# A fused graph layer on one core: bias of two groups by TensorE, a first tile in halves, and other places for the first block's marks, squares and bias additions

**Profiler page.** One profiled execution on the slowest core, in us unless ns is written; L12 is line 12 of the kernel. 1 busy time (PEld: TensorE's weight loads), 2 busy tenths in 40 slices (PEclk: granted clock), 3 DMA queues, 4 the chain that ended last, 5 costly groups with the idle time before them and its releaser, 6 DMA issues.

```text
span 923.1 us, 6373 instructions
## 1 busy us (share of the span) xinstructions
PE 913.8 (99%) x2460; PEld 433.7 (47%) x2460; DVE 847.4 (92%) x459; ACT 815.5 (88%) x341; POOL 186.9 (20%) x84
## 2 busy tenths in 40 slices
PE   8999999999999999999999999999999999999997
PEld 4554444444444444444444444444444444455545
DVE  6889999999899989999899898989989898998974
ACT  6989988989898998989899699897989789996981
POOL 0000000083001900046000640008300091001901
PEclk9999999999999999999999999999999999999999
DMA  9999897889797898879888789887998879887500
GB/s 344 405 425 423 344 392 302 327 315 332 294 339 286 310 335 320 287 283 337 323 305 320 280 311 338 312 288 285 338 326 299 321 280 332 319 305 277 201 23 25
DMA packets 40897, 281.73 MB, mean 305 GB/s; under 512 B 2976, under 2 KB 19616, under 8 KB 25376
## 3 DMA queue, kind: packets, MB, share of 16 engines
q1 hardware_dynamic: 32368, 276.77, 80.1%
q10 hardware_dynamic: 8496, 4.52, 1.6%
HBM read 277.09 MB, written 4.19 MB: 305 GB/s over the span
## 4 chain that ended last, share of the span: by engine, by line
PE 89%; SPq 4%; DMA 2%; issue 1%; ACT 1%; DVE 1%; POOL 0%; POOLq 0%; DVEq 0%
PE accT L828 76%; PE accT L839 10%; SPq L279 2%; DMA ring<-adj_tiles 2%; SPq L276 2%; PE turned L873 1%; PE last_acc L839 1%; ACT ring L412 1%; DVE pair_mark L568 0%; ACT ring L416 0%; DVE ring L549 0%; PE turned L891 0%; DVE hid L514 0%; ACT hid L375 0%; POOL rstd L359 0%
## 5 line engine op out<-in xcount | busy, mean ns | idle before, releaser
L828 PE MATMUL accT<-ring,hid 128*128 128x512 f32 x1792 | 772.5, 592 | 2.3 <-ACT hid L375 1.3
L828 PEld LDWEIGHTS accT<-ring,hid 128*128 128x128 f32 x1792 | 339.0, 190 | 423.9 <-issue 420.8
L416 ACT ACTIVATE ring<-ring 128x4096 f32<-128x4096 f32 x121 | 435.6, 3617 | 26.6 <-DVE ring L519 23.6
L412 ACT ACTIVATE ring<-ring 128x4096 f32<-128x4096 f32 x84 | 303.1, 3609 | 44.7 <-DVE ring L549 41.6
L568 DVE SCALAR_TENSOR_TENSOR pair_mark<-ring 128x4096 bf16<-128x4096 f32 x60 | 265.1, 4418 | 27.9 <-issue 21.6
L519 DVE SCALAR_TENSOR_TENSOR ring<-ring 128x4096 f32<-128x4096 f32 (+2 forms) x57 | 183.2, 3222 | 11.2 <-DMA ring<-adj_tiles 10.8
L549 DVE TENSOR_SCALAR ring<-ring 128x4096 f32<-128x4096 f32 x84 | 190.1, 2285 | 0.7 <-DMA ring<-adj_tiles 0.7
L266 POOL TENSOR_TENSOR neg_mean<-moments,pool_const 128x8 f32<-128x8 f32 x7 | 15.1, 2156 | 690.6 <-DVE moments L616 690.6
L575 DVE TENSOR_TENSOR marks<-marks,pair_mark 128x4096 bf16<-128x4096 bf16 x60 | 137.5, 2292 | 2.0
L839 PE MATMUL accT<-ring,hid 128*128 128x512 f32 (+1 forms) x256 | 104.2, 540 | 0.0
L839 PEld LDWEIGHTS accT<-ring,hid 128*128 128x128 f32 x256 | 45.0, 191 | 35.5 <-issue 31.3
(11 more groups left out here) (66 smaller groups left out, 209.3 us busy)
## 6 DMA issues: line engine op xcount, KB each, us to landing
ring<-adj_tiles SPq DMA_DIRECT2D x121, 2048.0 KB, 7.8
ring<-adj_tiles SPq DMA_DIRECT2D x27, 512.0 KB, 13.9
x_sb<-x SPq DMA_DIRECT2D x8, 512.0 KB, 9.0
hid<-xT_tiles SPq DMA_DIRECT2D x15, 256.0 KB, 14.2
out<-norm_sb ACTq DMA_DIRECT2D x7, 512.0 KB, 8.6
ring<-adj_tiles SPq DMA_DIRECT2D x2, 256.0 KB, 4.1
hid<-xT_tiles ACTq DMA_DIRECT2D x1, 256.0 KB, 3.5
out<-norm_sb ACTq DMA_DIRECT2D x1, 256.0 KB, 2.3
```

The source lines that it names most:

```text
L412: nc.scalar.activation(ring[:, t % R, :, :], ring[:, t % R, :, :], ACT.Square).then_inc(act_squared, 1)
L416: nc.scalar.activation(ring[:, t % R, :, :], ring[:, t % R, :, :], ACT.Tanh).then_inc(filtered, 1)
L828: last = nc.tensor.matmul(accT[:, parity, a, :], hid[:, t, c * D:(c + 1) * D], ring[:, t % R, c, a * BANK:(a + 1) * BANK], start=(t == 0 a ...
```

**Timings so far.**

- median of 3 runs: 924.8 us (924.7 to 924.89)
- the profiled execution's own time: 924.88 us
- its span: 923.1 us
- TensorE busy: 913.8 us, 99%
- VectorE busy: 847.4 us, 92%
- ScalarE busy: 815.5 us, 88%
- DMA, mean rate over the span: 305 GB/s
- granted TensorE clock: 1.00

**Reference program.**

```python
sim = jnp.tanh(adj * simlar)                 # simlar is adj
filt = sim * (adj > 0)
vals, idx = jax.lax.top_k(filt, 350)         # rows with 350 entries or fewer are kept whole
new_adj = scatter of the kept values
h2 = jnp.tanh(x @ W_proj + b_proj)
feat = jax.nn.relu(new_adj @ (h2 @ W_gcn) + b_gcn)
out = layernorm(x + feat, axis=-1)
```

**Modification.** The bias of hidden groups 0 and 1 is added by TensorE, as a product of a row of ones with the bias row that opens the PSUM accumulation; VectorE adds it for groups 2 to 15 only. The first 128 rows of group 0 are loaded, multiplied and passed through tanh by themselves, the other 384 behind the first product of tile 0. All four chunks of tile 0 are loaded by halves. The warm-up is four products in place of six and three. In the first block tile 9 is squared by VectorE, the bias additions of groups 10 and 11, of 12 and 13 and of 14 and 15 stand behind tiles 9, 10 and 12 (before: 8, 9 and 11), and the marks and their additions stand behind other tiles.

```diff
@@ -16,16 +16,18 @@
 FOLD_LAG = 2
 
 
-FIRST_DVE_SQUARES = (0, 1, 2, 5, 7, 11)
+FIRST_DVE_SQUARES = (0, 1, 2, 5, 7, 9, 11)
 DVE_SQUARES = (0, 2, 4, 8, 12)
 
+PRODUCT_BIASED = 2
+
 CHUNKED = (0, 1, 2, 3, 4, 5, 6)
 
 PIECES = ((0, 4), (4, 3), (7, 1))
 
 PIECEWISE = 5
 
-WARM_UP = (6, 3)
+WARM_UP = 4
 
 ALU = mybir.AluOpType
 ACT = mybir.ActivationFunctionType
@@ -134,15 +137,20 @@
         proj_loaded = sem("proj_loaded")
         gcn_loaded = sem("gcn_loaded")
         ident_loaded = sem("ident_loaded")
+        bias_row_loaded = sem("bias_row_loaded")
+
+        first_x_loaded = sem("first_x_loaded")
+        first_product = sem("first_product")
+        first_rows = sem("first_rows")
         xT_loaded = [sem(f"xT_loaded{q}") for q in range(NT)]
-        chunk_loaded = [sem(f"chunk_loaded{n}") for n in range(len(CHUNKED) * TC)]
+        chunk_loaded = {(t, c): sem(f"chunk_loaded{t}_{c}") for t in CHUNKED[1:] for c in range(TC)}
         tile_loaded = [sem(f"tile_loaded{s}") for s in range(R)]
         constants_set = sem("constants_set")
         hidden_product = sem("hidden_product")
         hidden_biased = sem("hidden_biased")
         hidden_ready = sem("hidden_ready")
         chunk_squared = sem("chunk_squared")
-        halves_loaded = [sem(f"half_loaded{a}") for a in range(BANKS)]
+        halves_loaded = [sem(f"half_loaded{n}") for n in range(TC * BANKS)]
         half_squared = sem("half_squared")
         half_filtered = sem("half_filtered")
         act_chunk_squared = sem("act_chunk_squared")
@@ -205,18 +213,15 @@
         CHUNK_SQUARES = [t for t in CHUNKED if t not in FIRST_DVE_SQUARES]
 
 
-        HIDDEN_FIRST = (0,)
         HIDDEN_AFTER = {0: (2,), 1: (3,), 2: (4, 5), 3: (6, 7), 4: (8, 9), 5: (10, 11), 6: (12, 13), 7: (14, 15)}
 
-        FINISHED_BEHIND = {1: (2, 1), 4: (5, 1), 5: (6, 2), 7: (8, 2), 8: (10, 2), 9: (12, 2), 11: (14, 2)}
+        FINISHED_BEHIND = {1: (2, 1), 4: (5, 1), 5: (6, 2), 7: (8, 2), 9: (10, 2), 10: (12, 2), 12: (14, 2)}
 
         AMID = {3: {1: 3}, 4: {1: 4}}
-        AMID_HALVES = {(0, 0): 0, (3, 0): 1}
 
         XT_AHEAD = {1: (2,), 2: (3,), 3: (4, 5), 4: (6, 7), 5: (8, 9), 6: (10, 11), 7: (12, 13), 8: (14, 15)}
 
-        FIRST_MARK = {3: 1, 4: 3, 8: 5, 10: 7, 12: 9, 14: 11, 15: 13}
-        FIRST_ADD = {5: 3, 8: 5, 10: 7, 12: 9, 14: 11, 15: 13}
+        FIRST_MARK = {3: (1,), 5: (3,), 8: (5, 7), 12: (9,), 13: (11,), 15: (13,)}
 
         POOL_STEPS = 6
         POOL_CONSTS = (EPS, -0.5, 1.5, -1.0)
@@ -276,7 +281,7 @@
                 sp.dma_start(hid[:, q, :], xT_tiles[q]).then_inc(xT_loaded[q], 16)
 
             def load_chunk(t, c):
-                sp.dma_start(ring[:, t, c, :], adj_tiles[0, t, :, c, :]).then_inc(chunk_loaded[t * TC + c], 16)
+                sp.dma_start(ring[:, t, c, :], adj_tiles[0, t, :, c, :]).then_inc(chunk_loaded[t, c], 16)
 
             def load_tile(b, t, freed):
                 s = t % R
@@ -291,10 +296,13 @@
                 sp.dma_start(x_sb[:, 0:groups, :], source).then_inc(x_loaded, 16)
 
             sp.dma_start(proj_sb[:, :], proj_consts).then_inc(proj_loaded, 16)
-            for a in range(BANKS):
-                sp.dma_start(half_chunk(0, a), adj_tiles[0, 0, :, 0, a * BANK:(a + 1) * BANK]).then_inc(halves_loaded[a], 16)
-            for c in range(1, TC):
-                load_chunk(0, c)
+            for c in range(TC):
+                for a in range(BANKS):
+                    sp.dma_start(half_chunk(c, a), adj_tiles[0, 0, :, c, a * BANK:(a + 1) * BANK]).then_inc(
+                        halves_loaded[BANKS * c + a], 16)
+                if c == 0:
+
+                    sp.dma_start(hid[:, 0, P:TC * P], xT_tiles[0, :, P:TC * P]).then_inc(xT_loaded[0], 16)
                 if c == 1:
                     load_xT(1)
             for t in range(1, NT):
@@ -370,12 +378,22 @@
 
         @block.scalar
         def _(act):
+            def first_hidden(done, part):
+
+                act.wait_ge(first_product, done)
+                nc.scalar.activation(hid[:, 0, part], hidden_psum(0)[:, part], ACT.Tanh).then_inc(first_rows, 1)
+
             def hidden(q, groups=1):
-                act.wait_ge(hidden_biased, q + groups)
+                if q < PRODUCT_BIASED:
+                    act.wait_ge(hidden_product, q)
+                    nc.scalar.activation(hid[:, q, :], hidden_psum(q), ACT.Tanh).then_inc(hidden_ready, 1)
+                    return
+                act.wait_ge(hidden_biased, q + groups - PRODUCT_BIASED)
                 nc.scalar.activation(hid[:, q:q + groups, :], hid[:, q:q + groups, :],
                                      ACT.Tanh).then_inc(hidden_ready, groups)
 
             def tanh_halves():
+                first_hidden(1, slice(0, D))
                 for c in range(TC):
                     for a in range(BANKS):
                         last = c == TC - 1 and a == BANKS - 1
@@ -385,8 +403,10 @@
                             act.wait_ge(half_squared, BANKS * c + a + 1)
                         nc.scalar.activation(half_chunk(c, a), half_chunk(c, a), ACT.Tanh).then_inc(
                             filtered if last else half_filtered, 1)
-                        if (c, a) in AMID_HALVES:
-                            hidden(AMID_HALVES[c, a])
+                        if (c, a) == (1, 0):
+                            first_hidden(2, slice(D, TC * D))
+                        if (c, a) == (3, 0):
+                            hidden(1)
 
             def tanh_chunks(t, between):
                 for c in range(TC):
@@ -454,7 +474,8 @@
                     if not first and t == (AT_NORM if b < NIB - 1 else NT - 1):
                         normalise(b - 1, out_rows[b - 1], GROUPS)
 
-            act.dma_start(hid[:, 0, :], xT_tiles[0]).then_inc(xT_loaded[0], 16)
+            act.dma_start(bias_row[:, :], proj_consts[0:1, D:2 * D]).then_inc(bias_row_loaded, 16)
+            act.dma_start(hid[:, 0, 0:P], xT_tiles[0, :, 0:P]).then_inc(first_x_loaded, 16)
             for b in range(NIB):
                 block_steps(b, b % 2)
             last_b = NIB - 1
@@ -505,7 +526,7 @@
         @block.vector
         def _(dve):
             def add_hidden_bias(q, groups=1):
-                dve.wait_ge(hidden_product, q + groups)
+                dve.wait_ge(hidden_product, q + groups - 1)
                 if groups == 2:
                     products = turned[:, :, :] if q % 4 == 0 else accT[:, 1, :, :]
                     products = products.rearrange("p g (c d) -> p (g c) d", c=TC)
@@ -522,18 +543,13 @@
             def square_halves():
                 for c in range(TC):
                     for a in range(BANKS):
-                        if c == 0:
-                            dve.wait_ge(halves_loaded[a], 16)
-                        elif a == 0:
-                            dve.wait_ge(chunk_loaded[c], 16)
+                        dve.wait_ge(halves_loaded[BANKS * c + a], 16)
                         last = c == TC - 1 and a == BANKS - 1
                         square(half_chunk(c, a), squared if last else half_squared)
-                        if (c, a) in AMID_HALVES:
-                            add_hidden_bias(AMID_HALVES[c, a])
 
             def square_chunks(t, between):
                 for c in range(TC):
-                    dve.wait_ge(chunk_loaded[t * TC + c], 16)
+                    dve.wait_ge(chunk_loaded[t, c], 16)
                     done = chunk_squared if c < TC - 1 else squared
                     if t in CHUNK_SQUARES:
                         nc.vector.tensor_scalar(ring[:, t, c, :], ring[:, t, c, :], 0.0, None, ALU.max).then_inc(done, 1)
@@ -629,10 +645,9 @@
                     if first:
                         if t in FINISHED_BEHIND:
                             add_hidden_bias(*FINISHED_BEHIND[t])
-                        if t in FIRST_MARK:
-                            mark_pair(b, FIRST_MARK[t])
-                        if t in FIRST_ADD:
-                            add_pair(b, FIRST_ADD[t])
+                        for pair in FIRST_MARK.get(t, ()):
+                            mark_pair(b, pair)
+                            add_pair(b, pair)
                         continue
                     counting = t - FOLD_LAG
                     if counting > 0 and counting % 2:
@@ -791,17 +806,33 @@
         def _(pe):
             def hidden(q):
                 pe.wait_ge(xT_loaded[q], 16)
-                if q >= 4:
-
-                    pe.wait_ge(hidden_biased, q - 3)
+                if q >= 4 + PRODUCT_BIASED:
+
+                    pe.wait_ge(hidden_biased, q - 3 - PRODUCT_BIASED)
+                elif q > 4:
+
+                    pe.wait_ge(hidden_ready, q - 4)
                 for c in range(TC):
                     last = nc.tensor.matmul(hidden_psum(q)[:, c * D:(c + 1) * D], hid[:, q, c * P:(c + 1) * P],
-                                            wp_sb, start=(c == 0), stop=(c == TC - 1), skip_group_check=True)
```

(41 more changed lines are left out.)

**Predicted.** TensorE was taken to set the time, with delays in block 0 reaching the end in full. Pause 9.9, less 0.9 (wait) and 0.2 (start), gave +8.8 us; the clock added 1.5: 935.0 us, range 932.0 to 937.5.

**Outcome.** New time over old: 1.0117, so slower.

The changed kernel takes 935.4 us (median of 4 runs, 935.24 to 935.98) against 924.75 us before in the same rounds (924.46 to 924.89): 1.0117 times as long, interval 1.0099 to 1.0134, or 10.6 us more. Its profiled execution took 935.37 us, with a span of 933.6 us (923.1 before).

What follows compares the result with a forecast made beforehand.

Steps and rivals of the forecast that it cites:

- When the bias addition would end: VectorE, first block: bias of groups 10 and 11 ends near 84.3 us, so TensorE stands still for 9.9 us.
- That nothing else holds TensorE afterwards: First block: tile 9 is ready near 86.8 us while TensorE is still busy with tile 8, so adds nothing.
- the wait of 0.87 us ahead of tile 10: TensorE's old wait in the first block, claimed to be swallowed: 0.9 us off the sum.
- The clock: After the pause at groups 14 and 15, TensorE resumes at 1.2 GHz for about 3 us: +1.5 us.
- The start: Start of the kernel: changes little; a half chunk lands earlier, a gain of 0.2 us.
- The sum: Whole kernel: 9.9 - 0.9 - 0.2 = +8.8 us, then +1.5 us for the clock, 935.0 us in all.
- The way to the other side: First block: tiles land much sooner, VectorE adds bias of 10 and 11 in time: 923.7 us; faster 0.05.

**Why the prediction was right, and where one of its steps was wrong.**

The main cause is an order on VectorE. In the first block the bias addition of hidden groups 10 and 11 empties the PSUM banks into which TensorE multiplies groups 14 and 15. The change puts it behind two marks, their additions and the square of tile 9, and so from 65.39 to 82.53 us; the products start at 83.89 in place of 74.45 us, and TensorE has no slack later to make that up but a wait of about 1 us. With only this addition, and the tanh behind it, put back behind tile 8, the changed kernel took 929.2 us in place of 935.4: 6.2 of the 10.6 us. How much of the delay of the addition comes from each of the marks and from the square was not tried singly; their rows add up to it.

- **When the bias addition would end: right.** The forecast added the durations on VectorE from the landing of tile 8 on and came to 84.3 us; it was 83.75 (82.53 + 1.22). VectorE started on tile 8 0.7 us earlier (62.44 against 63.18), the rest took as long as read, within 0.2 us.
- **That nothing else holds TensorE afterwards: right.** Tile 9's tanh ended at 86.3 us (82.64 + 3.62), where 86.8 was forecast and TensorE needed it near 94.3, and the wait of 0.87 us ahead of tile 10 vanished as forecast.
- **The clock: right.** The forecast gave 1.5 us for resuming at 1.2 GHz. The rows show a granted clock of 0.50 from 83 to 87.5 us and 3.55 us for products that took 1.79 before, 1.76 us more. With the pause filled by other products the clock stayed at 1.00 and the kernel took 933.6 us, 1.75 less. The Trainium skill, "TensorE: Matmul & The Clock Gate", section "What's actually happening", says that idleness lowers the clock and activity releases it, between these two levels. In this pause the trace agrees. At the start it does not in one case: in the kernel with the new start and ten warm-up products the clock fell at 8.0 us although TensorE had been busy for 3.00 of the 3 us before.
- **The start: wrong.** The forecast was a gain of 0.2 us from loading tile 0 by halves; tile 1 started 3.3 us later (19.90 against 16.56). The step that failed is that it looked at loads and at ScalarE's order and left TensorE's clock out, though the warm-up was cut from nine products to four and one-row products put in. The first rows of `x` also landed later: their product started at 5.84 us, where before that of group 0 started at 4.35. Their load is issued at 1.3 in place of 0.8 us, behind that of the bias row, and took 4.4 in place of 3.5 us to land. With the start of the change alone (its loads, warm-up and bias products, all marks, squares and other bias additions where they had been) the kernel took 927.4 us, 2.6 more than before. With ten warm-up products besides it took 926.6, which is not clear of 927.4, and with those and bias products of 128 rows it took 924.9, level with before. In that last kernel the product of the first rows started at 7.17 us, later still, so the late rows by themselves do not cost the 2.6 us.
- **The sum: right in size, wrong in make-up.** It held a pause of 9.9 us and 0.2 us of gain at the start. (Its terms come to 935.1, the forecast says 935.0.) The pause was 5.9 us, since TensorE arrived at it 3.3 us later. Both the gain and the loss at the start must drop out, because the pause ends when VectorE is done, whenever TensorE arrives: with the start of before the pause grew to 9.46 us and the kernel took 936.0 us against 935.4. So the wrong step cost the forecast only its 0.2 us. That was luck: the forecast did not say that the pause would take in a loss at the start, and the same start alone costs 2.6 us. Counted rightly, the sum is 9.4 us for the later start of groups 14 and 15 (83.89 against 74.45), 1.8 for the clock, and -1.0 for the wait ahead of tile 10 (1.03 from start to start), or 10.2 us; the last product of the kernel is 10.17 us later, and the time 10.6. The last 0.4 us lie behind the last product or outside the profiled span and were not followed up.

The way to the other side that had been named, tiles landing so early that VectorE is done in time, did not come about: with loads at 422 to 433 GB/s around the pause VectorE started on tile 8 0.7 us earlier, and the products of groups 14 and 15 started 9.4 us late.

What stays open: the change with only the addition of groups 10 and 11 put back took 929.2 us, 1.8 more than the new start alone. The traces of the two show about 0.6 us of waits for ScalarE's tanh ahead of tiles 9 and 10; the rest may lie in the start, which differs by up to 1 us from trace to trace (tile 1 at 19.90 to 20.85 us in four of them), but no trace shows it. And the late landing of the first rows was not tried by itself.

**What to carry to other kernels.**

When an operation moves to another place in an engine's program, look for the buffer that it empties as well as for the data that it makes, find the last user in turn of that buffer, and add up the rows that now stand ahead of it; a table of places that looks harmless can hold the busiest engine for 6 us. A wait that ends at a time set by another engine absorbs whatever happened ahead of it on the waiting one, so terms from before such a wait are not to be added to its length, and savings made there show only once the wait is gone. And where a warm-up is cut, read the distance of the next products in the trace before counting on their full speed.

**What the runs showed of the hardware.**

- Beside products of one row (a row of ones with a bias row, 512 columns) TensorE's clock did not stay up. In the kernel with the new start and ten warm-up products the clock had risen, and TensorE was busy for 3.00 of the 3 us from 5 to 8; then it was granted 0.50 from 8.0 to 11 us. With the same number of products of the same width over 128 rows it stayed at 1.00 and the kernel took 924.9 us in place of 926.6. In the changed kernel TensorE works without a listed wait from 5.84 us on, one-row products among its first, and still has the slow distance at 10.41 us (six instructions of 128 columns in 1.49 us, 0.83 at full speed). That the single row is the reason is argued, not shown: the clock rose at different times in the two traces with ten warm-up products, and the first wide product also started 0.4 us later.
- In the first microseconds the granted clock reads 1.00 while TensorE runs at half speed: in the changed kernel two instructions of 512 columns span 2.07 or 2.08 us at 3.14, 6.54 and 8.54 us, and the clock reads 1.00 throughout. The Trainium skill, "TensorE: Matmul & The Clock Gate", section "Wait — 56ns, not 53.3ns?", gives 426.7 and 215.7 ns from start to start of 512 columns at the two levels; the trace agrees with both: the first six warm-up products of the kernel before and the four of the changed one stand 0.43 us apart, and the 25 rows of the products that filled the pause span 5.56 us, 0.22 each. At the start of a kernel the distance of the rows is to be read, not the clock.
- In the long pause the clock was still 1.00 from 78 to 80.5 us and 0.50 from 81 us on, TensorE being idle since about 78 us.
